# Two-layer transformer block on one core: zero fills issued during the second layer's attention, second batch's gathers and sums moved into its prologue, maxima transposed at the end of a slot

## The chip, the cores and the metric

The kernel runs on one core of a Trainium2 chip. The metric is the device time of one execution in microseconds, lower is better; it is given as the median of three runs.

## The reference

Two adaLN layers run one after the other on x of shape (8, 512, 256). The part that matters here is the second half of layer 0 and all of layer 1:

```python
# layer 0: mixture of experts, 64 experts, top 6 of them for each token
a = relu2(einsum('th,ehi->tei', x2d, w1_experts)) * route_w
x = x + gb * (shared + einsum('tei,eih->th', a, w2_experts))
# layer 1: attention, 4 queries x 8 key heads of width 8, softmax over 512 keys
h = layernorm(x) * (1 + ca) + sa
scores = einsum('bsqhd,bthd->bqhst', qh, kh) * scale
a_dot = einsum('bqhst,bthd->bsqhd', softmax(scores), vh)
x = x + ga * (a_dot * (1 - w) + a_mem * w)
# layer 1: 32 experts of capacity C; top 4; tokens are scattered to slots, summed back
Xp = x[slots_token].reshape(E, C, d)
Y = einsum('eci,eid->ecd', silu(G) * U, W_down)
out = zeros((T, d)).at[slots_token].add(Y * slots_w)
x = x + gb * (out + shared)
```

## The kernel before

The program is a sequence of stages: layer 0's attention with routing (`layer_zero`), layer 0's experts (`experts_any`), layer 1's attention with routing (`layer_one`), layer 1's experts (`experts_capped`) and a last sum (`add_up`). `experts_any` runs 64 groups of four tiles of 128 token rows, two groups to a pass of a hardware loop; GpSimd meanwhile issues 28 writes of a constant tile, one for every two groups, which clear the rows `xs1_d` and the two sums `acc_d` that layer 1's experts use. `layer_one` begins with a prologue (`first_batch`, then 32 score maxima with the second batch's gathered rows added between them) and then runs 64 units of four slots. In every slot TensorE computes four score blocks for the maxima of the unit after the next, four transposed score blocks, the product with the values, and some side work for other batches; VectorE takes the maxima, ScalarE the exponentials. Once a unit the maxima are transposed into the single PSUM bank `misc`, copied by ScalarE, split into three bfloat16 parts by GpSimd and written beside the queries by six small DMAs, ahead of the next unit's transposed scores. All side work uses `misc` in turns: `take_bank` makes each user wait for the last reader of the one before. A batch period is eight units, 32 slots.

Of the kernel before, what the change touches and what calls it, by code (L numbers as in the profile page):

```python
# [8 lines left out]
I32 = mybir.dt.int32  # L9
# [4 lines left out]
P = 128  # L14
# [1250 lines left out]
def experts_any(nc, mem):  # L1265
# [6 lines left out]
    with ExitStack() as c:  # L1272
        def sb(n, s, t=F32):
            return c.enter_context(nc.sbuf_tensor(f"{n}_e0", s, t))

        def sem(n):
            return mem.sem(f"e0_{n}")
# [5 lines left out]
        aT = sb("aT", [P, GT, P])  # L1283
        y = sb("y", [P, 2, GT, C])
        wr = sb("wr", [P, 2, GT, C])
        fill = sb("fill", [P, 4, ROW1])
        ps_x = c.enter_context(nc.psum_tensor("ps_x_e0", [P, 2, 2, 256], F32))
        ps_h = c.enter_context(nc.psum_tensor("ps_h_e0", [P, 2, 4, P], F32))
        ps_y = c.enter_context(nc.psum_tensor("ps_y_e0", [P, 2, 2, 256], F32))
        x_in = [sem(f"x{k}") for k in range(2)]  # L1290
        y_st = [sem(f"yst{k}") for k in range(2)]

        cleared, filled = sem("cleared"), sem("filled")
        t_in, x_turned, xT_ok, h_ps, r_ok, aT_ok, y_ps, y_ok, picked = (
            sem(n) for n in ("t", "xturn", "xT", "h", "r", "aT", "yps", "y", "picked"))
        block = c.enter_context(nc.Block())
# [4 lines left out]
        def _(sp):  # L1301
# [13 lines left out]
            batches(nc.sync, body, NG)  # L1315
            for k in range(2):
                sp.wait_ge(y_st[k], 16 * (NG // 2))

        @block.gpsimd
        def _(pool):  # L1320

            nc.gpsimd.memset(fill[:, :, :], 0.0).then_inc(cleared, 1)
            pool.wait_ge(cleared, 1)
            nc.gpsimd.iota(fill[:, :, ID_COL].bitcast(I32), pattern=[[1, 4]], base=T, channel_multiplier=4).then_inc(cleared, 1)
            pool.wait_ge(cleared, 2)
            rows = [mem.xs1_d[1 + n * 4 * P:1 + (n + 1) * 4 * P, :] for n in range(SLOTS[1] // (4 * P))]
            sums = [mem.acc_d[m][n * 4 * P:(n + 1) * 4 * P, :] for m in range(NSUM) for n in range((T + 4 * P) // (4 * P))]
            for n, part in enumerate(rows + sums):
                pool.wait_ge(y_ok, 4 * n + 2)
                src = fill[:, :, :] if n < len(rows) else fill[:, :, 0:C]  # L1330
                nc.gpsimd.dma_start(part.rearrange("(p r) c -> p r c", r=4), src).then_inc(filled, 16)
            pool.wait_ge(filled, 16 * len(rows + sums))

        @block.tensor
        def _(t):
# [93 lines left out]
def layer_one(nc, mem):  # L1429
# [7 lines left out]
    K0 = MOE[0]["k"]  # L1437
    RING = 12
    TICKS = G * QB
    NST = 16 * (CC * len(a1["q_runs"]) + len(a1["k_runs"]) + 1)  # L1440
    NLD = 16 * (2 * RT + 1)
    LOW = -3.0e38
# [6 lines left out]
    with ExitStack() as c:  # L1449
# [3 lines left out]
        def sem(n):  # L1453
            return mem.sem(f"l1_{n}")
# [4 lines left out]
        def carve(words):  # L1459
# [63 lines left out]
        hid = sb("hid", [P, 2, S])  # L1523
        gated = sb("gated", [P, QB, C])

        st = c.enter_context(nc.psum_tensor("st_l1", [P, 3, 512], F32))
        side = c.enter_context(nc.psum_tensor("side_l1", [P, 3, 512], F32))
        pv = c.enter_context(nc.psum_tensor("pv_l1", [P, 512], F32))
# [3 lines left out]
        mrow = [sem(f"mrow{k}") for k in range(NBUF)]  # L1532
        mx_done, items, st_done, exp_done, pv_done, m_turned, m_copied, m_split, evac, o_turned, quotients, finished = (
            sem(n) for n in ("mx", "items", "st", "exp", "pv", "mT", "mcopy", "msplit", "evac", "oT", "quot", "fin"))
        init, cleared, vset, own, pown = (
            sem(n) for n in ("init", "cleared", "vset", "own", "pown"))
        got = [sem(f"got{r}") for r in range(RING)]
        added, base_ld, x_ok, a_var, a_rstd, a_xn, a_turn, a_h, a_proj, a_full, a_p0, a_rest, a_p1, a_p2, a_vps, a_v = (
            sem(n) for n in ("added", "basein", "x", "avar", "arstd", "axn", "aturn", "ah", "aproj", "afull", "ap0", "arest", "ap1", "ap2", "avps", "av"))
# [20 lines left out]
        def live(b):  # L1560
            return 0 <= b < B
# [113 lines left out]
        def _(pool):  # L1675
# [4 lines left out]
            def clear():  # L1680

                for k in range(NBUF):
                    g.memset(ks[k][:, :], 1.0).then_inc(init, 1)
                for k in range(2):
                    g.memset(hb[:, k], 0.0).then_inc(cleared, 1)
                g.memset(lower[:, :, :], 1.0).then_inc(cleared, 1)
                g.memset(bi[:, :, :], LOW).then_inc(cleared, 1)
                g.memset(cs[:, :, :, :], 0.0).then_inc(cleared, 1)
                g.iota(ebase[:, :], pattern=[[CAP, E]], base=1, channel_multiplier=0, allow_small_or_imprecise_dtypes=True).then_inc(cleared, 1)
                pool.wait_ge(cleared, 7)  # L1690
                g.affine_select(out=lower[:, :, :], in_=lower[:, :, :], compare_op=ALU.is_gt, fill=0.0, base=0,
                                pattern=[[1, N], [-1, N]], channel_multiplier=0).then_inc(cleared, 1)
                pool.wait_ge(cleared, 8)

            def gather(i):
                b, r = i // (QB * K0), i % RING
# [19 lines left out]
            def scatter(z, first, count):  # L1716

                if first == 0:
                    pool.wait_ge(d_w, z + 1)
                    pool.wait_ge(d_listed, z + 1)  # L1720
                    pool.wait_ge(c_hrow, 2 * z + 2)
                for n in range(first, first + count):
                    tile, k = n // K, n % K
                    g.indirect_dma_start(out=mem.xs1_d[0:SLOT1 + 1, :],  # L1724
                                         out_offset=bass.IndirectOffsetOnAxis(ap=sidx[:, z % 2, tile, k:k + 1], axis=0),
                                         in_=hb[:, z % 2, tile, :], in_offset=None,
                                         bounds_check=SLOT1, oob_is_err=False).then_inc(sent[z % 2], 16)
# [8 lines left out]
            def expert_rows(b):  # L1736

                pool.wait_ge(c_xn, b + 1)
                if b >= 2:
                    pool.wait_ge(sent[b % 2], 16 * QB * K * (b // 2))  # L1740
                for i in range(QB):
                    last = TT(hb[:, b % 2, i, 0:C], xn[:, 1, i], gates[:, 2, :], ALU.mult)
                last.then_inc(c_hrow, 1)
                g.iota(hb[:, b % 2, :, ID_COL].bitcast(I32), pattern=[[P, QB]], base=b * S, channel_multiplier=1).then_inc(pown, 1)
                do.n += 1
# [25 lines left out]
            def side_work(p, t):  # L1771
# [2 lines left out]
                    gather(n * QB * K0 + t)  # L1774
                if live(z) and 8 <= t < 8 + QB * K:
                    scatter(z, t - 8, 1)
                if live(a):
                    if t == 0:
                        pool.wait_ge(added, QB * K0 * (a + 1))
# [51 lines left out]
                        shift_rows(b)  # L1831

            g.memset(half[:, :], -0.5).then_inc(cleared, 1)
            for i in range(QB * K0):
                gather(i)
            pool.wait_ge(a_var, 1)
            pool.wait_ge(cleared, 1)
            TT(rstd[:, 0], mv[:, 0, :, 1], half[:, :], ALU.pow).then_inc(a_rstd, 1)
            clear()
            for i in range(10):  # L1840
                gather(QB * K0 + i)
            split(0)
            for i in range(10, QB * K0):
                gather(QB * K0 + i)
            for u in range(U):
                for s in range(QB):
# [20 lines left out]
        def _(s_):  # L1867
# [127 lines left out]
            for u in range(U):  # L1995
                for s in range(QB):
                    g = u * QB + s
                    if g >= 2:
                        wait(pv_done, g - 1)
                    for o in range(4):  # L2000
                        wait(st_done, g * 4 + o + 1)
                        act(pt[:, s % 2, ORDER[o], :], st[:, (g * 4 + o) % 3, :], ACT.Exp, scale=scale).then_inc(exp_done, 1)  # L2002
                        if s == 0 and o == 1 and u:
                            evacuate(u - 1)
                    if s == 0 and u + 1 < U:
                        copy_max(u + 1)
                    side_work(u // G, u % G * QB + s)
            evacuate(U - 1)
            last_batch(B - 1)
# [2 lines left out]
        def _(v):  # L2012
# [225 lines left out]
            def first_batch():  # L2238
# [34 lines left out]
                    TT(parts[0:q, m, 2, :], rest[0:q, m, :], parts[0:q, m, 1, :], ALU.subtract).then_inc(a_p2, 1)  # L2273
                first_rest(0)
                first_rest(1)
                third_part(0)
                first_rest(2)
                third_part(1)
                third_part(2)
                TS(low[:, :, :], full[:, 0:2, :], 0.0, None, ALU.min).then_inc(a_low, 1)  # L2280
                wait(a_exp, 1)
                STT(out=elu[:, :, :], in0=low[:, :, :], scalar=-1.0, in1=full[:, 0:2, :], op0=ALU.add, op1=ALU.max).then_inc(a_elu, 1)
                for i in range(QB):
                    if i:
                        wait(a_mem, i)
                    for _ in read_memory(0, i, (misc, pv, st[:, 0], st[:, 1])[i]):
                        settled()

            def last_batch(b):

# [50 lines left out]
                       gate5[:, :].unsqueeze(1).to_broadcast([P, 2, C]), ALU.mult).then_inc(g_gated, 1)  # L2341

            first_batch()
            wait(cleared, 8)
            for n in range(32):
                reduce_max(n)
                if n >= 8:
                    add(QB * K0 + n - 8)
            for u in range(U):
                if u % G == 0:  # L2350
                    work = side_work(u // G)
# [10 lines left out]
        def _(t_):  # L2362
# [187 lines left out]
            for u in range(U):  # L2550
                for s in range(QB):
                    g = u * QB + s
                    n = (u + 2) * 16 + s * 4
                    ahead = u + 2 < U
                    if ahead:
                        max_scores(n)
                    key_scores(g, 2)
                    if ahead:
                        max_scores(n + 1)
                    key_scores(g, 3)  # L2560
                    if s == 0 and u + 1 < U:
                        turn_max(u + 1)
                    side_work(u // G, u % G * QB + s)
                    if ahead:
                        max_scores(n + 2)
                    key_scores(g + 1, 0)
                    if ahead:
                        max_scores(n + 3)
                    key_scores(g + 1, 1)
                    values(u, s)  # L2570
                    if s == 2 and u:
                        turn_out(u - 1)
# [245 lines left out]
```

## Time and profile before

| | before |
|---|---|
| median of 3 runs | 2685.17 us (2678.53 to 2685.98) |
| the profiled execution's own time | 2676.04 us |
| its span | 2674.3 us |
| PE busy | 1981.5 us (74%) |
| DVE busy | 1805.5 us (68%) |
| ACT busy | 1283.4 us (48%) |
| POOL busy | 1219.9 us (46%) |
| mean granted TensorE clock | 0.876 of full speed |

PE is TensorE's matmuls, DVE VectorE, ACT ScalarE, POOL GpSimd. Shares over the whole span mix stages with different limits. The stages lie, by the timeline, about so: layer 0's attention and routing to 922 us, its experts to 1267 us, layer 1's prologue to 1380 us, its attention to 2400 us, its last routing and experts to the end.

### The profile page before, as it was taken

To read this page: it belongs to the slowest core of one execution; us is meant where nothing else is said; L and a number is where in the kernel's file an instruction comes from. 1 tells how busy PE (TensorE), PEld (TensorE's weight loads), DVE (VectorE), ACT (ScalarE), POOL (GpSimd) and SP (SyncE) were. 2 spreads that over 40 slices of the span, in tenths; PEclk is the share of its full clock that TensorE was granted. 3 is DMA by queue.
4 is the path that set the end of the run, shared out by engine and by line. 5 is a ranking of instruction groups with operands and counts; after the bars stand their busy time and mean duration, and the time that the engine had idled before them with its cause. 6 is when DMAs were issued, how large, how long until landed. Compare 5 with 4: busy or idle time off the path is not lost. (4 is left out here: it accounts for less than half of the span.)

```text
span 2674.3 us, 41645 instructions
## 1 busy us (share of the span) xinstructions
PE 1981.5 (74%) x12156; PEld 982.0 (37%) x12157; DVE 1805.5 (68%) x4129; ACT 1283.4 (48%) x2820; POOL 1219.9 (46%) x1501
## 2 busy tenths in 40 slices
PE   4577887788786488888267887888888878885690
PEld 1243444444443277777112222222222222223460
DVE  3345767777768344444477988788888886875374
ACT  1244454445442155555136766666666657572130
POOL 1213556555646500000544556657575735245582
PEclk7788898998887699999569989898989889897795
DMA  4445554553228588776423232323232312133367
GB/s 107 132 138 166 186 181 160 169 165 113 91 68 239 146 256 250 236 240 214 124 84 89 73 81 79 100 66 87 63 88 62 86 30 61 54 90 104 73 98 203
DMA packets 337804, 338.00 MB, mean 126 GB/s; under 512 B 92908, under 2 KB 300899, under 8 KB 337626
## 3 DMA queue, kind: packets, MB, share of 16 engines
q1 hardware_dynamic: 282154, 223.58, 28.1%
q0 software_dynamic: 43520, 107.56, 14.4%
q10 hardware_dynamic: 11952, 4.71, 0.6%
q8 instruction: 84, 1.38, 0.2%
q14 instruction: 94, 0.77, 0.1%
HBM read 172.41 MB, written 178.31 MB: 131 GB/s over the span
## 5 line engine op out<-in xcount | busy, mean ns | idle before, releaser
L2038 DVE TENSOR_REDUCE negmax_l<-side_l 128x1 f32<-128x512 f32 x1024 | 672.3, 682 | 177.1 <-PE side_l L2380 170.0
L2002 ACT ACTIVATE we<-st_l 128x512 f32<-128x512 f32 x1024 | 547.4, 595 | 268.6 <-PE st_l L2392 263.6
L2380 PE MATMUL side_l<-we 48*128 48x512 bf16 x1024 | 355.2, 413 | 74.9 <-DVE negmax_l L2038 61.0
L790 DVE TENSOR_REDUCE negmax_l<-side_l 128x1 f32<-128x384 f32 (+3 forms) x512 | 241.3, 483 | 191.8 <-PE side_l L1118 187.9
L2392 PE MATMUL st_l<-we 51*128 51x512 bf16 x1024 | 345.2, 408 | 26.4 <-ACT we L2002 15.6
L749 ACT ACTIVATE wall<-st_l 128x256 f32<-128x256 f32 (+3 forms) x512 | 200.0, 435 | 247.2 <-PE st_l L1131 241.4
L2400 PE MATMUL pv_l<-we 128*32 128x512 f32 x2048 | 294.4, 649 | 1.5 <-ACT we L2002 0.4
L559 POOL DMA_INDIRECT xs_d<-hb_l,gidx x192 | 195.8, 1020 | 74.2 <-issue 56.2
L1117 PE MATMUL side_l<-wall 96*128 96x384 bf16 (+3 forms) x512 | 168.6, 332 | 82.0 <-DVE negmax_l L790 60.1
L2380 PEld LDWEIGHTS side_l<-we 48*128 48x128 bf16 x1024 | 74.0, 95 | 402.3 <-DVE negmax_l L2038 284.8
L1384 DVE COPY xT_e<-ps_x_e 128x512 f32<-128x512 f32 x128 | 82.6, 686 | 190.5 <-PE ps_x_e L1341 190.5
L1700 POOL DMA_INDIRECT we<-ys_d,gidx x192 | 189.6, 988 | 45.6 <-issue 39.3
L1130 PE MATMUL st_l<-wall 99*128 99x256 bf16 (+3 forms) x512 | 170.7, 336 | 47.3 <-DMA wall<-mparts_l 39.5
L1712 POOL TENSOR_TENSOR mrest_l<-mcopy_l,mparts_l 16x128 f32<-16x128 f32 x64 | 30.5, 476 | 321.9 <-ACT mcopy_l L1885 321.6
L1360 PE MATMUL ps_h_e<-xT_e,wr_e 128*128 128x128 f32 x1024 | 131.1, 282 | 44.5 <-issue 30.2
L1724 POOL DMA_INDIRECT xs_d<-hb_l,sidx_l x128 | 130.7, 1021 | 42.1 <-issue 39.0
L1360 PEld LDWEIGHTS ps_h_e<-xT_e,wr_e 128*128 128x128 f32 x1024 | 120.8, 194 | 67.1 <-issue 66.7
L1408 ACT ACTIVATE wr_e<-wall 128x256 f32 x256 | 85.4, 404 | 85.1 <-issue 45.5
L1118 PE MATMUL side_l<-mask_q,identb 128*128 128x128 bf16 x512 | 122.6, 240 | 0.0
L1373 PE MATMUL ps_y_e<-wall,aT_e 128*128 x512 | 121.3, 380 | 0.3 <-ACT aT_e L1423 0.3
L1164 PE MATMUL misc_l<-wall 128*128 128x256 f32 (+1 forms) x320 | 100.1, 454 | 28.7 <-DVE mrest_l L801 15.6
L1131 PE MATMUL st_l<-mask_k,identb 128*128 128x128 bf16 x512 | 120.3, 236 | 0.0
(421 smaller groups left out, 3906.9 us busy)
## 6 DMA issues: line engine op xcount, KB each, us to landing
xs_d<-zrow_l POOLq DMA_DIRECT2D x32, 1024.0 KB
xin_e<-xs_d SPq DMA_DIRECT2D x64, 512.0 KB, 5.0
ys_d<-y_e SPq DMA_DIRECT2D x64, 512.0 KB, 3.1
wall<-q_stack SPq DMA_DIRECT2D x32, 384.0 KB
we<-q_stack SPq DMA_DIRECT2D x128, 96.0 KB
acc_d<-fill_e POOLq DMA_DIRECT2D x18, 512.0 KB, 5.4
wall<-in_L_ffn_w_experts SPq DMA_DIRECT2D x8, 1024.0 KB, 9.8
wall<-in_L_ffn_w_experts SPq DMA_DIRECT2D x16, 512.0 KB, 7.4
```

Source lines behind the costliest of these rows:

```text
L559: g.indirect_dma_start(out=mem.xs_d[0:SLOTS[0] + 1, :], out_offset=bass.IndirectOffsetOnAxis(ap=mem.gidx[:, z * QB + n // K, n % K:n % K + ...
L749: act(pt[:, s % 2, j, lo_:hi_], st[:, (g * 4 + j) % 3, lo_:hi_], ACT.Exp, scale=scale).then_inc(exp_done, 1)
L790: V.tensor_reduce(negmax[:, u % 2, j, s:s + 1], side[:, n % 3, 0:(s + 1) * P], axis=AX.X, op=ALU.max, negate=True).then_inc(items, 1)
L1117: mm(side[:, n % 3, 0:w_], qs[k][0:RD, j, s * P:(s + 1) * P], ks[k][0:RD, 0:w_], start=True, stop=False)
L1130: mm(st[:, n % 3, lo_:hi_], ks[k][0:KR, s * P:(s + 1) * P], qs[k][0:KR, j, lo_:hi_], start=True, stop=False)
L1360: op = mm(ps_h[:, h, q, :], wr[:, k, 2 * h + q, cc * P:(cc + 1) * P], xT[:, 2 * h + q, cc * P:(cc + 1) * P], start=(cc == 0), stop=(cc == ...
L1700: g.indirect_dma_start(out=yk[:, r, :], out_offset=None, in_=mem.ys_d[0:SLOTS[0] + 1, :], in_offset=bass.IndirectOffsetOnAxis(ap=mem.gidx[ ...
L2002: act(pt[:, s % 2, ORDER[o], :], st[:, (g * 4 + o) % 3, :], ACT.Exp, scale=scale).then_inc(exp_done, 1)
L2038: V.tensor_reduce(negmax[:, u % 2, max_col(j), s:s + 1], side[:, n % 3, :], axis=AX.X, op=ALU.max, negate=True).then_inc(items, 1)
L2380: mm(side[:, n % 3, :], qs[k][r:r + RD, h, s * P:(s + 1) * P], ks[k][r:r + RD, :], start=True, stop=True).then_inc(mx_done, 1)
L2392: mm(st[:, n % 3, :], ks[k][r:r + KR, s * P:(s + 1) * P], qs[k][r:r + KR, h, :], start=True, stop=True).then_inc(st_done, 1)
L2400: last = mm(pv[32 * j:32 * j + VW, :], vb[k][:, s, :], pt[:, s % 2, j, :], start=(s == 0), stop=(s == QB - 1))
```

## The change

Three things change. The 28 zero fills leave `experts_any` and are issued by GpSimd in `layer_one`, one at each odd slot below 28 of the first and of the second batch period; they read from `hb[:, 1]`, and two waits on `filled` are added ahead of that tile's and those rows' later users. In the prologue the second batch's gathers start earlier, nine of them ahead of `clear()` (three of these ahead of the first `rstd`), and 14 of its 24 adds are done in `first_batch`, the other 10 between the maxima 20 to 29. In the attention TensorE's `turn_max` goes from the middle of a unit's first slot, ahead of the side work, to its end, and ScalarE's `copy_max` from the end of the first slot to behind the first exponential of the second.

```diff
--- before.py
+++ after.py
@@ -1283,14 +1283,12 @@
         aT = sb("aT", [P, GT, P])
         y = sb("y", [P, 2, GT, C])
         wr = sb("wr", [P, 2, GT, C])
-        fill = sb("fill", [P, 4, ROW1])
         ps_x = c.enter_context(nc.psum_tensor("ps_x_e0", [P, 2, 2, 256], F32))
         ps_h = c.enter_context(nc.psum_tensor("ps_h_e0", [P, 2, 4, P], F32))
         ps_y = c.enter_context(nc.psum_tensor("ps_y_e0", [P, 2, 2, 256], F32))
         x_in = [sem(f"x{k}") for k in range(2)]
         y_st = [sem(f"yst{k}") for k in range(2)]
 
-        cleared, filled = sem("cleared"), sem("filled")
         t_in, x_turned, xT_ok, h_ps, r_ok, aT_ok, y_ps, y_ok, picked = (
             sem(n) for n in ("t", "xturn", "xT", "h", "r", "aT", "yps", "y", "picked"))
         block = c.enter_context(nc.Block())
@@ -1315,21 +1313,6 @@
             batches(nc.sync, body, NG)
             for k in range(2):
                 sp.wait_ge(y_st[k], 16 * (NG // 2))
-
-        @block.gpsimd
-        def _(pool):
-
-            nc.gpsimd.memset(fill[:, :, :], 0.0).then_inc(cleared, 1)
-            pool.wait_ge(cleared, 1)
-            nc.gpsimd.iota(fill[:, :, ID_COL].bitcast(I32), pattern=[[1, 4]], base=T, channel_multiplier=4).then_inc(cleared, 1)
-            pool.wait_ge(cleared, 2)
-            rows = [mem.xs1_d[1 + n * 4 * P:1 + (n + 1) * 4 * P, :] for n in range(SLOTS[1] // (4 * P))]
-            sums = [mem.acc_d[m][n * 4 * P:(n + 1) * 4 * P, :] for m in range(NSUM) for n in range((T + 4 * P) // (4 * P))]
-            for n, part in enumerate(rows + sums):
-                pool.wait_ge(y_ok, 4 * n + 2)
-                src = fill[:, :, :] if n < len(rows) else fill[:, :, 0:C]
-                nc.gpsimd.dma_start(part.rearrange("(p r) c -> p r c", r=4), src).then_inc(filled, 16)
-            pool.wait_ge(filled, 16 * len(rows + sums))
 
         @block.tensor
         def _(t):
@@ -1437,6 +1420,7 @@
     K0 = MOE[0]["k"]
     RING = 12
     TICKS = G * QB
+    EARLY = 14
     NST = 16 * (CC * len(a1["q_runs"]) + len(a1["k_runs"]) + 1)
     NLD = 16 * (2 * RT + 1)
     LOW = -3.0e38
@@ -1523,6 +1507,7 @@
         hid = sb("hid", [P, 2, S])
         gated = sb("gated", [P, QB, C])
 
+        fill = hb[:, 1]
         st = c.enter_context(nc.psum_tensor("st_l1", [P, 3, 512], F32))
         side = c.enter_context(nc.psum_tensor("side_l1", [P, 3, 512], F32))
         pv = c.enter_context(nc.psum_tensor("pv_l1", [P, 512], F32))
@@ -1532,8 +1517,8 @@
         mrow = [sem(f"mrow{k}") for k in range(NBUF)]
         mx_done, items, st_done, exp_done, pv_done, m_turned, m_copied, m_split, evac, o_turned, quotients, finished = (
             sem(n) for n in ("mx", "items", "st", "exp", "pv", "mT", "mcopy", "msplit", "evac", "oT", "quot", "fin"))
-        init, cleared, vset, own, pown = (
-            sem(n) for n in ("init", "cleared", "vset", "own", "pown"))
+        init, cleared, filled, vset, own, pown = (
+            sem(n) for n in ("init", "cleared", "filled", "vset", "own", "pown"))
         got = [sem(f"got{r}") for r in range(RING)]
         added, base_ld, x_ok, a_var, a_rstd, a_xn, a_turn, a_h, a_proj, a_full, a_p0, a_rest, a_p1, a_p2, a_vps, a_v = (
             sem(n) for n in ("added", "basein", "x", "avar", "arstd", "axn", "aturn", "ah", "aproj", "afull", "ap0", "arest", "ap1", "ap2", "avps", "av"))
@@ -1690,7 +1675,17 @@
                 pool.wait_ge(cleared, 7)
                 g.affine_select(out=lower[:, :, :], in_=lower[:, :, :], compare_op=ALU.is_gt, fill=0.0, base=0,
                                 pattern=[[1, N], [-1, N]], channel_multiplier=0).then_inc(cleared, 1)
-                pool.wait_ge(cleared, 8)
+                g.iota(fill[:, :, ID_COL].bitcast(I32), pattern=[[1, 4]], base=T, channel_multiplier=4).then_inc(cleared, 1)
+                pool.wait_ge(cleared, 9)
+
+            fills = [mem.xs1_d[1 + n * 4 * P:1 + (n + 1) * 4 * P, :] for n in range(SLOT1 // (4 * P))]
+            plain = len(fills)
+            fills += [mem.acc_d[m][n * 4 * P:(n + 1) * 4 * P, :] for m in range(NSUM) for n in range((T + 4 * P) // (4 * P))]
+
+            def zero(n):
+
+                src = fill[:, :, :] if n < plain else fill[:, :, 0:C]
+                g.dma_start(fills[n].rearrange("(p r) c -> p r c", r=4), src).then_inc(filled, 16)
 
             def gather(i):
                 b, r = i // (QB * K0), i % RING
@@ -1716,6 +1711,8 @@
             def scatter(z, first, count):
 
                 if first == 0:
+                    if z == 0:
+                        pool.wait_ge(filled, 16 * len(fills))
                     pool.wait_ge(d_w, z + 1)
                     pool.wait_ge(d_listed, z + 1)
                     pool.wait_ge(c_hrow, 2 * z + 2)
@@ -1736,6 +1733,8 @@
             def expert_rows(b):
 
                 pool.wait_ge(c_xn, b + 1)
+                if b == 1:
+                    pool.wait_ge(filled, 16 * len(fills))
                 if b >= 2:
                     pool.wait_ge(sent[b % 2], 16 * QB * K * (b // 2))
                 for i in range(QB):
@@ -1774,6 +1773,8 @@
                     gather(n * QB * K0 + t)
                 if live(z) and 8 <= t < 8 + QB * K:
                     scatter(z, t - 8, 1)
+                if p in (0, 1) and t % 2 and t < 28:
+                    zero(p * 14 + t // 2)
                 if live(a):
                     if t == 0:
                         pool.wait_ge(added, QB * K0 * (a + 1))
@@ -1831,16 +1832,18 @@
                         shift_rows(b)
 
             g.memset(half[:, :], -0.5).then_inc(cleared, 1)
-            for i in range(QB * K0):
+            for i in range(QB * K0 + 3):
                 gather(i)
             pool.wait_ge(a_var, 1)
             pool.wait_ge(cleared, 1)
             TT(rstd[:, 0], mv[:, 0, :, 1], half[:, :], ALU.pow).then_inc(a_rstd, 1)
+            for i in range(3, 9):
+                gather(QB * K0 + i)
             clear()
-            for i in range(10):
+            for i in range(9, EARLY + 6):
                 gather(QB * K0 + i)
             split(0)
-            for i in range(10, QB * K0):
+            for i in range(EARLY + 6, QB * K0):
                 gather(QB * K0 + i)
             for u in range(U):
                 for s in range(QB):
@@ -2002,8 +2005,8 @@
                         act(pt[:, s % 2, ORDER[o], :], st[:, (g * 4 + o) % 3, :], ACT.Exp, scale=scale).then_inc(exp_done, 1)
                         if s == 0 and o == 1 and u:
                             evacuate(u - 1)
-                    if s == 0 and u + 1 < U:
-                        copy_max(u + 1)
+                        if s == 1 and o == 0 and u + 1 < U:
+                            copy_max(u + 1)
                     side_work(u // G, u % G * QB + s)
             evacuate(U - 1)
             last_batch(B - 1)
@@ -2273,9 +2276,13 @@
                     TT(parts[0:q, m, 2, :], rest[0:q, m, :], parts[0:q, m, 1, :], ALU.subtract).then_inc(a_p2, 1)
                 first_rest(0)
                 first_rest(1)
+                add(QB * K0)
                 third_part(0)
+                add(QB * K0 + 1)
                 first_rest(2)
+                add(QB * K0 + 2)
                 third_part(1)
+                add(QB * K0 + 3)
                 third_part(2)
                 TS(low[:, :, :], full[:, 0:2, :], 0.0, None, ALU.min).then_inc(a_low, 1)
                 wait(a_exp, 1)
@@ -2285,6 +2292,8 @@
                         wait(a_mem, i)
                     for _ in read_memory(0, i, (misc, pv, st[:, 0], st[:, 1])[i]):
                         settled()
+                for n in range(4, EARLY):
+                    add(QB * K0 + n)
 
             def last_batch(b):
 
@@ -2341,11 +2350,11 @@
                        gate5[:, :].unsqueeze(1).to_broadcast([P, 2, C]), ALU.mult).then_inc(g_gated, 1)
 
             first_batch()
-            wait(cleared, 8)
+            wait(cleared, 9)
             for n in range(32):
                 reduce_max(n)
-                if n >= 8:
-                    add(QB * K0 + n - 8)
+                if EARLY + 6 <= n < QB * K0 + 6:
+                    add(QB * K0 + n - 6)
             for u in range(U):
                 if u % G == 0:
                     work = side_work(u // G)
@@ -2558,8 +2567,6 @@
                     if ahead:
                         max_scores(n + 1)
                     key_scores(g, 3)
-                    if s == 0 and u + 1 < U:
-                        turn_max(u + 1)
                     side_work(u // G, u % G * QB + s)
                     if ahead:
                         max_scores(n + 2)
@@ -2567,6 +2574,8 @@
                     if ahead:
                         max_scores(n + 3)
                     key_scores(g + 1, 1)
+                    if s == 0 and u + 1 < U:
+                        turn_max(u + 1)
                     values(u, s)
                     if s == 2 and u:
                         turn_out(u - 1)
```

## Rows read from the trace of the kernel before

**Rows 1.** Timeline of PE, last groups of layer 0's experts: start us, us, instruction.

```profile
1206.65 2.02 PE L1360 MATMUL ps_h_e<-xT_e,wr_e 128*128 128x128 f32 x16 [1.51 <-issue]
...
1217.48 2.02 PE L1360 MATMUL ps_h_e<-xT_e,wr_e 128*128 128x128 f32 x16 [1.59 <-issue]
...
1238.02 2.02 PE L1360 MATMUL ps_h_e<-xT_e,wr_e 128*128 128x128 f32 x16 [0.38 <-ACT wr_e L1408]
...
1247.70 2.02 PE L1360 MATMUL ps_h_e<-xT_e,wr_e 128*128 128x128 f32 x16 [0.41 <-ACT wr_e L1408]
```

**Rows 2.** Timeline of DVE in layer 1's prologue, first and last maxima.

```profile
1341.96 5.47 DVE L2038 TENSOR_REDUCE negmax_l<-side_l 128x1 f32<-128x512 f32 x9 [7.09 <-PE side_l L2380]
...
1377.78 2.48 DVE L2038 TENSOR_REDUCE negmax_l<-side_l 128x1 f32<-128x512 f32 x4
```

**Rows 3.** Waits in layer 1's attention, 1500 to 2300 us: total us, times, longest.

```profile
PE misc_l L2424 <- ACT mcopy_l L1885: 17.3, 18, 1.6
...
PE st_l L2392 <- DMA we<-mparts_l: 3.2, 3, 1.2
```

## The prediction

> The change acts in three stretches, each with its own limit.
>
> Layer 0's experts are bound by PE. While the fills run, two groups take 1217.48 - 1206.65 = 10.8 us, and PE stands idle 1.5 to 1.6 us at the head of each pass; after the last fill two groups take 1247.70 - 1238.02 = 9.7 us and that idle time is 0.4 us [rows 1]. The idle time goes when the fills go, so I put it down to their traffic, though the rows name only "issue". Without fills, 28 pairs save about 1.15 us each: 32 us.
>
> Layer 1's prologue is bound by DVE. The 32 maxima run from 1341.96 to 1380.26 us, 38.3 us, where nine without adds take 5.47 us, 0.61 each, so 32 would take 19.5 us [rows 2]. The other 19 us are 24 adds and waits for gathers. Fourteen adds move into gaps, mostly the 7.09 us that DVE waits for the first scores [rows 2]; ten adds and a few late gathers stay, some 6 us. I take 12 us saved, after 1 us lost to adds that delay the projections' chain.
>
> In the attention, side work behind the transposed maxima waits for ScalarE's copy, 17.3 us in 800 us [rows 3]; the later transpose takes that away, but PE then meets other waits. The copied maxima also arrive 2 to 3 us later, beside 28 fills, while the wait for them is only 3.2 us now [rows 3]. I take both together as a loss of 3 us.
>
> The sum is 32 + 12 - 3 = 41 us: 2685 - 41 = 2644 us.
>
> The strongest way to the other side: the idle time in the experts stage has another cause and stays, and the later maxima with the fills' traffic stall PE by 1 us in each of the 64 units, 64 - 12 = 52 us more, 2737 us.
>
> I predict 2644 us, with a range of 2624 to 2668 us; faster by over 0.3% has a chance of 0.89, within 0.3% 0.05, slower 0.06.

## The result and the profile after

| | before | after |
|---|---|---|
| median | 2685.57 us (4 runs, 2678.53 to 2702.13) | 2655.0 us (4 runs, 2650.23 to 2660.39) |
| the profiled execution's own time | 2676.04 us | 2650.23 us |
| its span | 2674.3 us | 2648.2 us |
| layer 0's experts, first transposition to end of last product | 343.5 us | 311.7 us |
| from there to the first product with the values | 113.1 us | 98.2 us |
| attention, first to last product with the values | 1049.1 us | 1071.0 us |
| from there to the end of the span | 246.1 us | 244.3 us |

The ratio of after to before is 0.988, with an interval of 0.9845 to 0.9915: 1.2% faster. Between the two profiles the experts give 31.8 us and the prologue 14.9 us, and the attention takes 21.9 us back; the rest of the span changes by about 1 us, and the sum is the 26.1 us between the spans. The medians differ by 30.6 us; the profiled execution of before is one of its quicker ones, so the two profiles show the attention's loss somewhat too large.

The head of the page after: the span, and each engine's busy time, share and instructions.

```profile
span 2648.2 us, 41644 instructions
...
PE 1996.4 (75%) x12156; PEld 979.5 (37%) x12157; DVE 1808.3 (68%) x4129; ACT 1285.7 (49%) x2820; POOL 1226.0 (46%) x1500
```

The work is the same. TensorE's busy time even grew, by 15 us, although no matmul was added: its mean granted clock is 0.871 of full speed here and 0.876 before. The timeline of TensorE in layer 0's experts, the heads of two passes of the loop, which answer to [rows 1]:

```profile
1187.49 2.02 PE L1343 MATMUL ps_h_e<-xT_e,wr_e 128*128 128x128 f32 x16 [0.42 <-ACT wr_e L1391]
...
1197.17 2.02 PE L1343 MATMUL ps_h_e<-xT_e,wr_e 128*128 128x128 f32 x16 [0.42 <-ACT wr_e L1391]
```

A pass of the loop, which is two groups, takes 9.68 us, and TensorE idles 0.42 us at its head where it idled 1.5 to 1.6 us while the fills ran. The timeline of VectorE in layer 1's prologue, against [rows 2]:

```profile
1308.38 12.64 DVE L2041 TENSOR_REDUCE negmax_l<-side_l 128x1 f32<-128x512 f32 x21 [3.15 <-PE side_l L2389]
...
1330.16 3.67 DVE L2041 TENSOR_REDUCE negmax_l<-side_l 128x1 f32<-128x512 f32 x6
```

Twenty-one maxima go without an add between them, nine follow with adds (left out), and the last two are the first of the six in the second row, so that the 32 end 23 us after the first starts, at 1331.4 us. Before, the add behind the last of them ends where the row of four begins, 35.8 us after the first. The waits of TensorE in the attention, 1500 to 2300 us, against [rows 3]: total us, times, longest.

```profile
PE side_l L2389 <- DVE negmax_l L2041: 46.7, 112, 2.4
PE st_l L2401 <- DMA we<-mparts_l: 15.5, 11, 2.4
```

The first row is TensorE waiting for a free score bank, the second its wait for the small DMAs that bring the split maxima (`mparts_l`). The wait for ScalarE's copy of the maxima, 17.3 us before, is gone. The wait for the split maxima rose from 3.2 to 15.5 us.

### The profile page after: what moved, and what is told of

The parts are those of the page before. It is cut to its first block and busy times, and to the rows that moved or that the text cites. A ratio compares the mean times of both kernels' runs of the same rounds, so it can differ in the third digit from the quotient of the medians.

```text
span 2648.2 us, 41644 instructions
## 1 busy us (share of the span) xinstructions
PE 1996.4 (75%) x12156; PEld 979.5 (37%) x12157; DVE 1808.3 (68%) x4129; ACT 1285.7 (49%) x2820; POOL 1226.0 (46%) x1500
## 5 line engine op out<-in xcount | busy, mean ns | idle before, releaser
L2389 PE MATMUL side_l<-we 48*128 48x512 bf16 x1024 | 363.3, 419 | 80.1 <-DVE negmax_l L2041 68.0
L2409 PE MATMUL pv_l<-we 128*32 128x512 f32 x2048 | 302.6, 666 | 1.9 <-ACT we L2005 0.4
L1695 POOL DMA_INDIRECT we<-ys_d,gidx x192 | 195.7, 1019 | 46.9 <-issue 42.5
L1343 PE MATMUL ps_h_e<-xT_e,wr_e 128*128 128x128 f32 x1024 | 131.1, 282 | 12.7 <-ACT wr_e L1391 11.9
```

Source lines behind the costliest of these rows:

```text
L1343: op = mm(ps_h[:, h, q, :], wr[:, k, 2 * h + q, cc * P:(cc + 1) * P], xT[:, 2 * h + q, cc * P:(cc + 1) * P], start=(cc == 0), stop=(cc == ...
L1695: g.indirect_dma_start(out=yk[:, r, :], out_offset=None, in_=mem.ys_d[0:SLOTS[0] + 1, :], in_offset=bass.IndirectOffsetOnAxis(ap=mem.gidx[ ...
L2389: mm(side[:, n % 3, :], qs[k][r:r + RD, h, s * P:(s + 1) * P], ks[k][r:r + RD, :], start=True, stop=True).then_inc(mx_done, 1)
L2409: last = mm(pv[32 * j:32 * j + VW, :], vb[k][:, s, :], pt[:, s % 2, j, :], start=(s == 0), stop=(s == QB - 1))
```

## Why a fill delays TensorE in layer 0's experts

The rows at the head of a pass name only "issue". The instructions of the line that reads the expert numbers, `value_load`, name more. First before, then after: duration ns min/median/max, first and last start.

```profile
L1351 PEldq TENSOR_LOAD <-table_e x64: 299/308/1750, 922.5 to 1260.8; - x64
```

```profile
L1334 PEldq TENSOR_LOAD <-table_e x64: 298/303/483, 923.1 to 1229.5; - x64
```

This load of one word of the table from SBUF into a register of TensorE's sequencer takes 0.30 us when undisturbed. With the fills in the stage, every second load falls in a fill's transfer and takes 1.2 to 1.75 us: of the five loads between 1203 and 1229 us three are long, and the median is 1.41 us. The expert's products are addressed by this register, and the 1.1 us that a long load takes more is what the head of the pass lost. All 28 long loads together take 31.9 us more than 0.30 us each would, and the stage is 31.8 us longer. By which way a write lengthens the load no run here shows. By the Trainium skill, page "Runtime: NRT & Kernel Launch", section "Instruction fetch mechanics", register loads (there from HBM; this one reads SBUF) are round trips of about 200 ns each, and a taken branch whose target is not at hand has to wait for it to be fetched by DMA. The trace agrees with the first in kind, at 300 ns; for the second it shows no sign here, since between 945 and 1215 us of before the two instruction queues moved one packet each.

## Experiments

Six kernels were run. The times of a kernel and those of the kernel before beside it come from the same chip; the 2655.0 us of the kernel after were measured beside 2685.6 us, so against them the ratios to the kernel before are the better comparison. The letters T, U, F, N, P, L, F2 and T2 name the explanations that each expectation sets against each other. The batch periods of the attention are measured from every eighth to the next eighth of ScalarE's copies of the output accumulator.

### The maxima's transpose and copy put back (e1_turn_back)

```diff
--- after
                     key_scores(g, 3)
+                    if s == 0 and u + 1 < U:
+                        turn_max(u + 1)
                     side_work(u // G, u % G * QB + s)
...
-                    if s == 0 and u + 1 < U:
-                        turn_max(u + 1)
                     values(u, s)
```

and in ScalarE's program `copy_max(u + 1)` behind the fourth exponential of the first slot again.

> The kernel after with the maxima's transpose and copy put back at their old place in a unit's first slot; the fills stay in the attention and the prologue stays changed. Theory T (the later transpose costs what the attention lost, 21.8 us from the first to the last product with the values, 1070.4 against 1048.6 us): the attention falls to 1050 to 1056 us, the wait of the transposed scores for the split maxima goes from 82.0 us back towards 25.8 us, and the kernel takes about 2655 - 17 = 2638 us. Rival F (the fills in the attention cost it): the attention stays near 1070 us and the kernel at 2655 us.

Measured: 2650.9 us (4 runs, 2638.3 to 2659.8) beside 2682.9 us for before, ratio 0.9869 (0.9807 to 0.9932). The attention of its profile took 1070.7 us, not 1050 to 1056. Its first batch period took 126.0 us, which is what after has there (124.9) and not what before has (118.5). The whole time does not decide: 0.9807 to 0.9932 of 2682.9 us is 2631 to 2665 us, which holds the 2638 us of theory T and the 2655 us of rival F. The waits for the split maxima, of matmuls and weight loads over the whole attention, did fall, from 82.0 to 45.4 us and not to 25.8 us, and the attention of the profile is no shorter for it. This speaks against theory T; the later transpose alone, below, settles it.

### The fills put back into the experts (e2_fills_back)

```diff
--- after
+        @block.gpsimd            # experts_any, as in the kernel before
+        def _(pool):
...
-                if p in (0, 1) and t % 2 and t < 28:
-                    zero(p * 14 + t // 2)
```

> The kernel after with the 28 fills put back into layer 0's experts; the later transpose and the changed prologue stay. Theory T: the experts stage goes back from 309.6 to 341 us, the attention stays at 1064 to 1070 us, and the kernel takes about 2655 + 32 - 3 = 2684 us. Rival F: the attention falls to about 1049 us and the kernel takes 2655 + 32 - 22 = 2665 us.

Measured: 2671.4 us (10 runs, 2657.5 to 2677.4), ratio 0.995 (0.9926 to 0.9973). The experts stage took 343.2 us, the attention 1055.8 us, its first two periods 116.3 and 131.1 us. Putting the fills back cost about 16 us net of the 32 us that the stage grew, so it gave the attention about 15 us; by the ratios to the kernel before, 0.995 and 0.988, it is 19 us and 13 us. That is nearer to rival F than to theory T, and between the two.

### Tiny writes in the experts (e3_tiny_writes)

```diff
--- after
+            for n, part in enumerate(rows + sums):     # in experts_any, on GpSimd
+                pool.wait_ge(y_ok, 4 * n + 2)
+                nc.gpsimd.dma_start(part.rearrange("(p r) c -> p r c", r=4)[:, :, 0:16],
+                                    fill[:, :, :]).then_inc(filled, 16)
```

> The kernel after, to which 28 writes of 64 bytes a row (32 KB each instead of 512 or 584 KB) are added in layer 0's experts, issued by GpSimd at the old places. If the fills' bytes made TensorE idle at the head of each pass, the stage stays at 310 to 314 us and the idle time at 0.4 us. If the issuing by GpSimd or the mere presence of its transfers did it, the idle time is 1.5 to 1.6 us again and the stage takes 341 us.

Measured: 2648.0 us (a single run), the stage 312.0 us, TensorE's idle time at a pass's head 0.42 us. The register load, in the same view as above:

```profile
L1348 PEldq TENSOR_LOAD <-table_e x64: 298/303/484, 927.8 to 1234.5; - x64
```

The same 28 issues at the same places, at 0.71 us of GpSimd each, delay nothing when they carry 32 KB. It is what the fills move, and not that GpSimd issues them, that made TensorE's register load slow.

### A lighter GpSimd at slot 15 (e4_light_pool)

The kernel after; three of the four pieces of GpSimd's minimum, and the same part of the exponential that follows it, are left out.

```diff
--- after
-                        for m in range(CC):
-                            for i in range(2):
-                                last = g.tensor_scalar(low[:, m, i * 256:(i + 1) * 256], ...)
+                        last = g.tensor_scalar(low[:, 1, 256:512], full[:, 1, 256:512], 0.0, None, ALU.min)
```

> The kernel after, with three quarters of GpSimd's minimum at a period's slot 15 (3.3 us there, once in a period) and of the exponential behind it left out. Theory P (the split of the maxima comes late because GpSimd, full from slot 12 to 20, reaches it late, 5.0 us after the copy in the fourth period): the wait of the transposed scores at the end of a period's fifth unit, 2.45 us in the fourth period, falls under 0.5 us, that unit takes about 16 to 17 instead of 19.6 us, and the kernel is 10 us shorter. Rival L (the later transpose is itself too late for the six small transfers, whatever GpSimd has to do): this wait stays over 2 us and the time the same.

Measured: 2637.2 us (a single run, of a kernel with less work). Here is the path from ScalarE's copy of the maxima to GpSimd's split of them in the fourth period's fifth unit, first of after, then of this kernel: start us, us, instruction.

```profile
1796.24 0.25 ACT L1888 ACTIVATE mcopy_l<-misc_l 16x128 f32<-16x128 f32 x1
...
1801.24 0.67 POOL L1707 TENSOR_TENSOR mrest_l<-mcopy_l,mparts_l 16x128 f32<-16x128 f32 x1
...
1807.99 0.61 PE L2401 MATMUL st_l<-we 51*128 51x512 bf16 x2 [2.45 <-DMA we<-mparts_l]
```

```profile
1794.89 0.25 ACT L1886 ACTIVATE mcopy_l<-misc_l 16x128 f32<-16x128 f32 x1
...
1797.64 0.42 POOL L1707 TENSOR_TENSOR mrest_l<-mcopy_l,mparts_l 16x128 f32<-16x128 f32 x1
...
1804.14 0.39 PE L2399 MATMUL st_l<-we 51*128 51x512 bf16 x2 [0.56 <-DMA we<-mparts_l]
```

GpSimd reaches the split 2.75 us behind the copy instead of 5.0 us, and the wait falls from 2.45 to 0.56 us. The clock falls in both all the same: the granted clock is 0.50 from 1808 us in after and from 1805 us here, and the next pair of these matmuls takes 1.03 us in both. The unit takes 16.7 us instead of 19.65 us; before has 16.0 us there. That is theory P for this unit, with a wait a little over the 0.5 us that it named. The next unit stays at 24.6 us in both, where before has 17.2 us. In each of the batch periods 3 to 6 the fifth unit's wait is 0.53 to 0.58 us here, instead of 1.18 to 2.45 us, but the sixth unit's is 5.00 and 6.13 us in two of them, where after has 1.08 and 2.06 us, so that the waits for the split maxima between 1500 and 2300 us sum to 18.0 us instead of 15.5 us. A lighter GpSimd moves the wait more than it removes it.

### The later transpose alone (e5_turn_alone)

The kernel before with the last hunks of the change only, for TensorE and ScalarE.

> The kernel before with the later transpose and copy of the maxima alone. With the earlier runs, in which putting both back into the kernel after took it to 2650.9 from 2655.0 us with spreads of 20 and 10 us, the sum is open. Theory U (the units tell it: in each of the batch periods 2 to 5 of the kernel after the third unit is 1.7 us and the last 0.7 us shorter, the fourth 3.4, the fifth 1.5 and the sixth 1 to 2.6 us longer, about 2.5 us net a period): the kernel is 8 to 14 us slower than before, 0.3 to 0.5%. Rival N (the later transpose is neutral, and the attention of single profiles moves with the granted clock, 0.87 to 0.96 in its periods): within 4 us of before.

Measured: 2682.9 us (12 runs, 2675.4 to 2690.3) beside 2683.2 us (21 runs), ratio 0.9993 (0.9969 to 1.0017): rival N. The waits show where what is won is lost again. TensorE in the batch periods 3 to 6, first of before, then of this kernel: total us, times, longest.

```profile
PE side_l L2380 <- DVE negmax_l L2038: 26.7, 44, 5.8
PE misc_l L2406 <- DVE negmax_l L2038: 12.8, 24, 1.3
PE misc_l L2424 <- ACT mcopy_l L1885: 11.2, 12, 1.6
...
PE misc_l L2429 <- ACT mcopy_l L1885: 2.7, 4, 0.7
...
PE st_l L2392 <- DMA we<-mparts_l: 0.7, 1, 0.7
```

```profile
PE side_l L2380 <- DVE negmax_l L2038: 33.0, 84, 1.2
PE st_l L2392 <- DMA we<-mparts_l: 13.7, 8, 2.4
...
PE misc_l L2406 <- DVE amem_l L2081: 6.5, 4, 1.9
...
PE misc_l L2406 <- DVE hid_l L2224: 5.0, 4, 1.2
```

Both waits for the copy (13.9 us) and the transpose's own wait for the maxima (12.8 us) are gone. In their place stand 13 us more for the split maxima, 6.3 us more for the bank `side_l`, and 11.5 us of waits of the transpose for side work (`amem_l`, `hid_l`) that now comes ahead of it. That is 30.8 us for 26.7 us, and these four periods are 12.8 us longer here (565.4 against 552.6 us), the 2.5 us net a period of theory U and a little more. But the first period is 4.3 us and the seventh 6.6 us shorter, the second 1.7 us longer, and the attention takes 1051.9 against 1049.2 us.

### The fills moved, nothing else (e6_fills_alone)

The kernel before with the fills taken from `experts_any` and issued in the first two batch periods; prologue and transpose as before.

> The kernel before with the move of the fills alone; prologue and transpose as before. Theory F2 (the experts give 31.8 us, and the fills take 13 to 16 us back in the first two batch periods, where the stores that precede a unit's loads land later and the split maxima, issued behind these loads, come later still): 15 to 19 us faster than before, the experts stage near 311 us, the first period 6 to 8 us and the second 2 to 5 us longer than 118.5 and 131.8 us, the others the same. Rival T2 (the fills cost the attention nothing by themselves, only together with the later transpose): 30 to 32 us faster, with periods of 118 to 120 and 131 to 133 us.

Measured: 2663.0 us (10 runs, 2652.8 to 2682.8), ratio 0.9932 (0.9899 to 0.9965), about 20 us faster where the experts stage gave 32.4 us (311.1 against 343.5). The first batch period in before, then here: us, busy us (x) of each engine, granted clock, DMA share, GB/s.

```profile
1389.00:1508.00 119.00, 96.04 (x608) 27.39 (x608) 99.15 (x189) 83.97 (x170) 52.37 (x73) 0.96 0.31 86
```

```profile
1360.00:1486.00 126.00, 98.83 (x606) 27.96 (x606) 99.14 (x188) 83.49 (x169) 60.92 (x86) 0.92 0.46 146
```

VectorE and ScalarE do the same work; the period is 7.8 us longer (126.3 against 118.5 us), TensorE's clock 0.92 instead of 0.96, and the DMA engines move 146 GB/s instead of 86. Over all profiles the first period took 123.9 to 126.3 us in the five kernels with fills in it and 114.2 to 118.5 us in the three without; the second 132.6 to 136.4 against 131.1 to 133.5 us. By the means of these, 125.2 less 116.3 and 134.4 less 132.1, the fills cost 11 us. The amount is that of theory F2, with a second period that is only 0.8 us longer here instead of 2 to 5 us; the 30 to 32 us of rival T2 would be a ratio of 0.988 to 0.989, outside the interval. Of the first period's 7.8 us TensorE's waits for the split maxima hold 4.9 us (10.6 against 5.7 us) and its busy time, at the lower clock, 2.8 us. GpSimd is not late: in all eight units of the period it begins to split the maxima 0.32 to 0.52 us behind ScalarE's copy, with the fills as without them.

Where the longest wait comes from can be followed in the kernel after. SyncE's queue in the first period's sixth unit: start us, us, instruction.

```profile
1409.90 0.60 SPq L1608 DMA_DIRECT2D v_blocks<-we  x1
1417.59 0.79 SPq L1560 DMA_DIRECT2D we<-q_stack  x1
...
1420.70 0.45 SPq L1562 DMA_DIRECT2D we<-v_blocks  x1
1421.20 4.14 SPq L1570 DMA_DIRECT2D we<-mparts_l  x6
```

and TensorE behind it:

```profile
1426.44 0.61 PE L2401 MATMUL st_l<-we 51*128 51x512 bf16 x2 [8.27 <-DMA we<-mparts_l]
```

The same place in before:

```profile
1451.84 0.60 SPq L1623 DMA_DIRECT2D v_blocks<-we  x1
1456.71 0.79 SPq L1575 DMA_DIRECT2D we<-q_stack  x1
...
1459.82 0.45 SPq L1577 DMA_DIRECT2D we<-v_blocks  x1
1460.32 4.14 SPq L1585 DMA_DIRECT2D we<-mparts_l  x6
...
1467.05 0.61 PE L2392 MATMUL st_l<-we 51*128 51x512 bf16 x2 [3.33 <-DMA we<-mparts_l]
```

And with the fills moved alone:

```profile
1428.43 0.60 SPq L1608 DMA_DIRECT2D v_blocks<-we  x1
1433.51 0.79 SPq L1560 DMA_DIRECT2D we<-q_stack  x1
...
1443.17 0.61 PE L2393 MATMUL st_l<-we 51*128 51x512 bf16 x2 [4.94 <-DMA we<-mparts_l]
```

SyncE may load the next batch's first unit only when all its stores have landed. That took 4.9 us from the last store's issue before and 7.7 us with two fills (issued at 1408.93 and 1412.32 us) on the same 16 DMA engines. The split maxima are issued behind these loads in program order, and TensorE stood for 8.27 us, where the longest such wait of before is 3.33 us.

With the fills moved alone the stores land nearly as before, in 5.1 us, and the wait is 4.94 us: the late landing that theory F2 named is not what costs there. What the trace shows instead is that SyncE's eleven store issues take 9.2 us instead of 7.9 us, and in the period's second unit that its six issues for the split maxima take 4.98 us instead of 4.11 us and TensorE waits 3.68 us instead of 0.90 us. The late landing goes with a fill close to the last store: the stores took 7.7, 9.1 and 7.0 us in the three kernels with fills and later transpose, where a fill was issued 1.0 and 1.3 us ahead of the last store or 0.4 us behind it, 5.1 us in the two with the old transpose, where the fill came 1.1 to 1.2 us behind, and 4.9 us in the three without fills. So at this place fills and later transpose cost more together than apart: the wait is 3.33 us before, 4.94 us with the fills alone, none with the later transpose alone, 2.40 us with later transpose and new prologue, and 8.27 us in the kernel after. The first period as a whole is no longer for it: 124.9 us in after against 126.3 us with the fills alone.

By the Trainium skill, page "DMA: Bandwidth & Descriptors", section "Queues, rings and completion order", each DMA engine takes packets in turn from all queues that have work; the later landing in the kernel after agrees with that, though no run here separates the turn-taking from a shared limit of the memory.

## Why the prediction was right in the experts and the prologue, and wrong in the attention

The change was forecast at 2644 us and measured at 2655.0 us against 2685.6 us before, ratio 0.988 (0.9845 to 0.9915). The main cause of the gain is that the 28 zero fills left layer 0's experts: that stage went from 343.5 to 311.7 us. With the fills moved alone, the kernel took 2663.0 us beside 2683.2 us (ratio 0.9932, 0.9899 to 0.9965).

- The experts, forecast to give 32 us by 28 passes of 1.15 us: they gave 31.8 us. The forecast took it from the few passes behind the last fill and put the idle time down to the fills' traffic. That held. With 28 writes of 32 KB at the same places the stage took 312.0 us, so what the fills move did it and not their issue. What the forecast could not name is the step in between: TensorE's load of the expert word into a register takes 0.30 us, and 1.2 to 1.75 us while a fill is being moved. The 28 long loads take 31.9 us more than 28 short ones.
- The prologue, forecast to give 12 us: 14.9 us between the profiles (113.1 to 98.2 us from the last expert's product to the first product with the values). The loop of the 32 maxima gave 12.8 us of them (35.8 to 23.0 us); the forecast had put its old length at 38.3 us, by counting four maxima that already belong to the attention. The 1 us that adds ahead of the loop were to cost did not show: the first maximum even came 2.3 us sooner after the experts. Nor did the ten adds left in the loop cost 6 us: the loop is 3.5 us over the 19.5 us that 32 maxima take by themselves. The profiles with the old prologue have 112.5 to 113.1 us, those with the new one 97.4 to 101.3 us. In whole time, the new prologue and the later transpose together took the kernel to 2671.4 us beside 2682.9 us, and the later transpose alone did nothing, so about 11 us are the prologue's.
- The attention, forecast to lose 3 us for the later maxima and the fills together: this step failed. It lost 12 to 15 us in whole time (32.4 us gained in the experts but 20.2 us in the whole kernel when the fills alone moved; 16.4 us lost for 31.5 us when they were put back), and 21.9 us between the two profiles. The whole times carry intervals of 6 to 9 us either way, so these are estimates. Nor is it where the strongest objection put a loss, in maxima that arrive 1 us too late in each of the 64 units: the later transpose alone left the kernel at 2682.9 beside 2683.2 us (ratio 0.9993, 0.9969 to 1.0017). In four of the eight batch periods (a batch period is eight units) 26.7 us of TensorE's waits for the copy and for the maxima go and 30.8 us of others come, 13 us of them for the split maxima; these periods are 12.8 us longer in the profile and others 10.9 us shorter. The fills cost it, by 11 to 13 us, in the two periods into which they were put: 125.2 against 116.3 us and 134.4 against 132.1 us on the mean of the profiles.
- Of how they cost it the forecast had the transfers but not the order: it read 3.2 us of waiting for the split maxima in 800 us as slack in the whole stage. Those 800 us leave out the first batch period, where the same view of the kernel before has a wait of 3.33 us already, at the place where SyncE first waits for its stores to land, then loads, then issues the maxima. With the fills moved alone that wait became 4.94 us, and 8.27 us in the kernel after. Over the first period, by the profiles before and with the fills moved alone, these waits rose from 5.7 to 10.6 us and TensorE's busy time by 2.8 us, at a granted clock of 0.92 instead of 0.96. The stores landed late (7.7 us against 4.9 us) only where later transpose and fills met; with the fills alone they took 5.1 us, and SyncE's issues were longer, 9.2 us for eleven stores against 7.9 us. Why an issue takes longer beside a fill no run here shows, and no run put writes of few bytes in the fills' place in the attention.

In sum 31.8 us and 11 to 15 us were gained and 12 to 15 us lost, 28 to 35 us, and 30.6 us were measured; the forecast's 41 us is too large by the attention's term, 3 us where it was 12 to 15 us.

What stays open: why the profile of the kernel with the fills in the attention and the old transpose shows as long an attention (1070.7 us) as the kernel after. Single profiles scatter: the kernel after took 1071.0 us for its attention, and 1063.7 us with 28 small writes added to the experts, which leave the attention's program as it is. So the split of the loss between two profiles is not sure to better than some 7 us.

## What to carry to other kernels

A background write is not free because its issuing engine is idle: look at what else is in flight, down to the register loads of a loop with computed addresses, and compare the passes with it and without it in the same trace. Moved work is worth its gain at the old place less its cost at the new one, and the cost at the new place has to be read there, in the very slots it goes to, at the wait with the least slack; an average over the rest of the stage hides it. Where waits are many and short, taking one kind away can give nothing, as the engine then meets the next: count all of them before and after.

## What the hardware showed that was not expected

- A `TENSOR_LOAD` of one word from SBUF by TensorE's sequencer takes 0.30 us and up to 1.75 us beside a 512 or 584 KB write issued by GpSimd; beside writes of 32 KB at most 0.48 us. The same load on ScalarE moved little: median 0.55 us with fills, 0.53 us without, at most 0.93 and 0.76 us.
- Executions of one kernel on one chip spread by up to 30 us: with the fills moved alone 2652.8 to 2682.8 us, the mean granted clock of TensorE going from 0.877 in the quickest to 0.864 in the slowest. Four executions can't place a change of 5 us in such a kernel.
- How long a group of small stores took to land went with about a microsecond in the time of one bulk write, at one place of eight profiles whose kernels differ in other things too: 7.0 to 9.1 us from the issue of the last store of a group with a 512 KB write issued between 1.3 us ahead of it and 0.4 us behind it, 5.1 us with that write 1.1 to 1.2 us behind it, 4.9 us without.
- A wait can cost more than its length. After the stops of 2.45 and 8.27 us in the kernel after, the next of TensorE's 512-column matmuls took 0.60 to 0.63 us instead of 0.39 us. Around the longer stop the granted clock went from 1.00 (1411 to 1416 us) to 0.50 (1421 to 1427 us), the lower of its two levels, 1.2 GHz. A short stop does not always spare it: with three quarters of one GpSimd minimum left out, the stop of 2.45 us became 0.56 us, and the clock behind it was 0.50 all the same.
